# A three-layer field-interaction tower with an MLP on one core: the first two chunks' squares share three banks, the MLP weights' halves move into the last chunk's gap, and layer 1's direct part moves behind step 7's rounding

## The chip, the cores and the metric

One core of a Trainium2 chip runs the whole kernel. The metric is the device time of one execution in microseconds (us), the median over several runs. The kernel before takes 2515.58 us (three runs, 2515.36 to 2515.76).

## What is computed

For 2048 rows, 39 table lookups give x0 (39 fields of 16 values). Three layers follow; each multiplies every field of x0 with every field of its input and contracts the products with a weight tensor:

```python
x0 = inputs; xk = inputs; direct = []
for idx, (W, b) in enumerate(params):
    z = relu(einsum('bhd,bkd,hks->bsd', x0, xk, W) + b[None, :, None])
    if idx != n_layers - 1:
        half = z.shape[1] // 2
        xk = z[:, :half, :]
        direct.append(z[:, half:, :])
    else:
        direct.append(z)
logit = sum(concatenate(direct, axis=1), axis=-1)   # 256 values a row
h = concatenate([logit, dense_ctx], axis=1)
h = maximum(h @ W_top1 + b_top1, 0); h = maximum(h @ W_top2 + b_top2, 0)
y = h @ W_top3
```

## The kernel before

**Tiles, chunks, steps.** The rows are cut into 16 tiles of 128, and the 16 values d of a field into four groups of 4. A tile and a group make a chunk of 512 columns; there are 64 chunks, numbered 0 to 63. Layers 1 and 2 of a chunk are ten steps each. A step multiplies two copies of x0 fields, spread over 128 partitions in `xb`, with the layer's input in PSUM (VectorE, `product`, L705) and contracts the 128x1024 product with two weight tiles. Fp32 steps (kind P in `KIND`) go to TensorE as they are (`plain`, L816, two fp32 matmuls, shown as x4 passes). The other kinds are split: ScalarE rounds the product to fp32r (`round_`, L520), GpSimd (kind G, `low`, L385) or VectorE (kind V, L710) makes the remainder, and TensorE contracts the rounded part with both weight halves `wh` and `wl` (`high`, L826) and the remainder with `wh` one step later (`low`, L836).

**The order in a chunk.** Every engine runs a list written out by hand, 20 places k a chunk, and a step is named by its k. Steps 0 to 5 are the later six of layer 1 of chunk c; steps 6 to 9 are the first four of layer 1 of chunk c+1; steps 10 to 19 are layer 2 of chunk c. When step 5 is contracted, ScalarE takes the group from PSUM: the direct half to `dir0` (`direct1`, L532, at k = `DIRECT1_AT` = 7, ahead of step 7's rounding), then the half that goes on, in two relus (`upper` L523, `lower` L526, at k = 8), which raise `xk2_ready` for VectorE's product of step 10. Chunk 63 has no steps 6 to 9.

**Layer 0** of chunk c+2 runs at the same places, as squares: since x_i x_j is half of (x_i+x_j)² less squares, TensorE transposes x (L792), makes seven tiles of sums (`sums`, L799, one of them small), ScalarE squares them (`square`, L506; the small one in two parts, `rest_squares`, L510 and L512), and TensorE contracts the squares (`contract0`, L804 and L806). All seven use one bank, `aux_ps`. ScalarE's `copy_x` (L501, L502) takes x out of PSUM for this and for the copy that SP writes to DRAM and spreads into `xb` (L316); a spread waits for a number of products.

**The start.** Chunk 0's squares come first, on three banks in turn (`early_ps`). Then chunk 1's squares run, on `aux_ps` alone, with steps 6 to 9 of "chunk -1" (the first four layer-1 steps of chunk 0) between them on all engines. ScalarE then makes chunk 1's direct part and relus, and the loop over tiles begins. GpSimd gathers table rows (L379): 39 for tile 0, then 13 of tile 1 ahead of the first remainders, and in chunk 0 twice the usual number.

**The end.** In chunk 63 SP loads the MLP's first weights into free `xb` space (L352 to L354). ScalarE rounds them at step 13 (`wt1h`, L619; `wx`, L620), into the space of weight tiles 0 to 5 of `wh`, and VectorE makes the low halves at step 15 (L762, L764). Behind step 19, VectorE makes the low parts of both dense halves (L782) and then of four feature blocks (`low_feat`, L776). TensorE starts the MLP (L953, L956) when both dense halves and block 0 are there.

Of the kernel before, what the change touches and what calls it, by code (L numbers as in the profile page):

```python
# [48 lines left out]
DIRECT0_AT, UPPER0_AT, LOWER0_AT, RELU2_AT, DIRECT1_AT, RELU1_AT = 2, 3, 4, 5, 7, 8  # L49
# [82 lines left out]
def build(nc, ids, tables, x0_dram, sel0_d, inc_d, w0a_d, w0b_d, w1_d, w2_d, b_d, dense_d, wt1_d, wx_d, bt1_d, wt2_d, bt2_d,  # L132
          wt3_d, out):
    ctx = ExitStack()
    with ctx:
# [41 lines left out]
        def stage(rows, a, b):  # L177
# [17 lines left out]
        assert SPL[5] < L2  # L195
        wt1h, wt1l = (v[:, 0:4].rearrange("p q j m -> p (q j m)").rearrange("p (t n) -> p t n", n=H1)
                      for v in (wh, wl))
        wx = wh[0:DX, 4:6].rearrange("p q j m -> p (q j m)")


# [6 lines left out]
        early_ps = (ps[:, 6, :], ps[:, 7, :], aux_ps, ps[:, 7, :], aux_ps, ps[:, 7, :], aux_ps)  # L207
# [155 lines left out]
        def _(pool):  # L363
# [64 lines left out]
            early = 13  # L428
            for f in range(early):
                gather(f)  # L430
            for k in range(L1B, L2):
                if KIND[k] == "G":
                    low(0, 0, -1, k)

            def tile(T, ref, fields, first=False, last=False):

                todo = [list(f) for f in fields]
                for c in range(CPT):
                    for k in range(STEPS):
# [5 lines left out]
                        n = GATHERS[c].count(k) * (1 + (first and c == 0))  # L445
# [26 lines left out]
            tile(0, 0, (range(early, cut + late), rest, start), first=True)  # L472
# [9 lines left out]
        def _(act):  # L482
# [57 lines left out]
            for g in range(2):  # L540
                if g:
                    act.wait_ge(rows_written, 16)
                copy_x(0, AUX * g)
                if g:
                    rest_squares(0, 1, AUX + 1)
                for t in range(FULL0):
                    square(0, AUX * g + 2 + t, t, aux_ps if g else early_ps[t + 1])
                    if t == 0 and not g:
                        rest_squares(0, 0, 1, early_ps[0])
                    s = t - (FULL0 - PRE)  # L550
                    if g and 0 <= s < PRE and KIND[L1B + s] != "P":
                        round_(0, 0, -1, L1B + s)
                act.wait_ge(squares_done, g + 1)
                direct0(g)
                act.wait_ge(z0_read, g + 1)
                upper(0, z0_ps[:, g], xk1_upper)
                act.wait_ge(xk1_upper, g + 1)
                lower(0, z0_ps[:, g], xk1_ready)

            def tile(T, ref, first=False, last=False):  # L560
                for c in range(CPT):
                    end = last and c == CPT - 1
                    no0 = last and c >= 2
                    for k in range(STEPS):
                        aux = AUX * (c + 2)
                        if k == DIRECT0_AT and not end and not (first and c == 0):

                            act.wait_ge(squares_done, T * CPT + c + 2)
                            if c == 0:
# [4 lines left out]
                        if k == UPPER0_AT and not end and not (first and c == 0):  # L574
                            act.wait_ge(z0_read, T * CPT + c + 2)
                            upper(0, z0_ps[:, (c + 1) % 2], xk1_upper)
                        if k == LOWER0_AT and not end and not (first and c == 0):
                            act.wait_ge(xk1_upper, T * CPT + c + 2)
                            lower(0, z0_ps[:, (c + 1) % 2], xk1_ready)
# [88 lines left out]
        def _(dve):  # L668
# [52 lines left out]
            rest_low(0, 0, early_ps[0])  # L721
            dve.wait_ge(xk1_ready, 1)
            waiting = None
            for s in range(PRE):
                if s == 1:
                    rest_low(0, 1)
                dve.wait_ge(xb_in[s], 32)
                product(0, 0, -1, L1B + s)
                if waiting:
                    low(*waiting)  # L730
# [4 lines left out]
            def tile(T, ref, first=False, last=False):  # L735
                for c in range(CPT):
                    end = last and c == CPT - 1
                    waiting = None
                    for k in range(STEPS):
                        if (CPT * ref + c, k) not in STEPSET:  # L740
                            if waiting:
                                low(*waiting)
                                waiting = None
                            continue
# [13 lines left out]
                        if end and k == L2 + 5:  # L758

                            dve.wait_ge(mlp_high, 2)  # L760
                            dve.wait_ge(split_done, SPLITS[CHUNKS - 1, L1B - 1])
                            dve.tensor_tensor(wt1l, wt1, wt1h, ALU.subtract).then_inc(mlp_low, 1)  # L762
                            r = slice(2 * GAP, DX)
                            dve.tensor_tensor(wx[r], wx_st[r], wx[r], ALU.subtract).then_inc(mlp_low, 1)  # L764
# [14 lines left out]
            r = slice(GAP, 2 * GAP)  # L779
            for i in range(2):  # L780
# [3 lines left out]
            for s in range(blocks - 1):  # L784
                low_feat(s)
            low_feat(blocks - 1)

        @block.tensor
        def _(pe):
# [84 lines left out]
            transposes(0)  # L874
            pe.wait_ge(aux_read, 1)
            for i, t in enumerate((FULL0, 0, 1)):
                sums(t, early_ps[i])
            for t in range(FULL0):
                pe.wait_ge(aux_read, 2 + t)
                contract0(t, 0, t == 0, False)  # L880
                if t + 2 < FULL0:
                    sums(t + 2, early_ps[t + 3])
            pe.wait_ge(rest_ready, 1)
            contract0(FULL0, 0, False, True)

            transposes(1)
            order = (FULL0, *range(FULL0))
            for i, t in enumerate(order):
                if i == 1:
                    pe.wait_ge(rest_ready, 2)  # L890
                else:
                    pe.wait_ge(aux_read, READS + max(i, 1))
                sums(t)
                if i:
                    contract0(order[i - 1], 1, i == 1, False)
                if i >= T0 - PRE:
                    late = contract(0, 0, -1, L1B + i - (T0 - PRE), late)
            pe.wait_ge(aux_read, 2 * READS)
            contract0(FULL0 - 1, 1, False, True)
# [43 lines left out]
            pe.wait_ge(mlp_low, 2)  # L943
            for s in range(blocks + 2):
                if s < blocks:
                    if s == 0:
                        pe.wait_ge(dense_low, 2)
                    pe.wait_ge(feat_low, s + 1)
                    for m in range(H1 // 128):
# [4 lines left out]
                        for t in range(2):  # L954
                            for w, x in ((wt1h, Ph), (wt1l, Ph), (wt1h, Pl)):
                                i = pe.matmul(o_, w[:, t, ms], x[:, feat_slot(s), t, :], start=False, stop=t == 1 and x is Pl)  # L956
# [77 lines left out]
```

## Time and profile before

| | |
|---|---|
| median of three runs | 2515.58 us |
| the profiled execution | 2515.79 us, span 2514.0 us |
| TensorE busy | 2454.0 us, 98% of the span |
| VectorE, ScalarE, GpSimd busy | 86%, 65%, 74% |
| mean granted TensorE clock | 0.994 of full |
| chain that ended last | TensorE 90%, GpSimd 3%, VectorE, ScalarE and issue 2% each |

The busy share is a mean over stages; the stages that the change touches are short, so they are read from windows of the trace, the chain of waits and the order of instructions in time. A row's first number is its start from the beginning of the span.

### The profile page before, as it was taken

Reading aid. Unit: us, or ns where it says so; the run is one execution under the profiler, and the core shown is the slowest. Engines: PE = TensorE matmul, PEld = TensorE weight load, DVE = VectorE, ACT = ScalarE, POOL = GpSimd, SP = SyncE. Lnnn points to the kernel's source line nnn. Section 1 sums busy time; section 2 is a strip of 40 time slices with the busy share of each in tenths; the row PEclk is TensorE's granted clock in tenths of the full one; section 3 lists DMA queues with packets and bytes.
Section 4 is the critical chain, followed back from the end, with each engine's and each line's share of the span. In section 5 each row is a group of like instructions: output and inputs, shape, how many; then the busy total and the mean of one; then the engine's idle time right before and its main releaser. Section 6 shows DMA issues by size and latency. Waiting matters only on the chain.

```text
span 2514.0 us, 32633 instructions
## 1 busy us (share of the span) xinstructions
PE 2454.0 (98%) x8726; PEld 1608.1 (64%) x8726; DVE 2156.4 (86%) x1873; ACT 1644.2 (65%) x2120; POOL 1869.6 (74%) x1269
## 2 busy tenths in 40 slices
PE   5799999999999999999999999999999999999989
PEld 2466666666666666666666666666666666666655
DVE  1499899999989999999999999899999999999980
ACT  1566676767667676766767676676767667676653
POOL 6588778777877878787787778788787887865550
PEclk9899999999999999999999999999999999999999
DMA  2676667667757766866776676577667667766730
GB/s 73 136 161 149 136 148 169 134 135 163 153 124 154 157 137 136 171 142 136 152 162 137 135 167 148 122 161 155 136 140 171 139 135 156 159 135 133 169 83 0
DMA packets 214716, 352.60 MB, mean 140 GB/s; under 512 B 34382, under 2 KB 47566, under 8 KB 214588
## 3 DMA queue, kind: packets, MB, share of 16 engines
q1 hardware_dynamic: 194717, 347.07, 62.6%
q0 software_dynamic: 19968, 5.15, 2.2%
q8 instruction: 15, 0.25, 0.0%
q14 instruction: 16, 0.13, 0.0%
HBM read 346.97 MB, written 5.12 MB: 140 GB/s over the span
## 4 chain that ended last, share of the span: by engine, by line
PE 90%; POOL 3%; DVE 2%; issue 2%; ACT 2%; DMA 0%; ACTq 0%; DVEq 0%; POOLq 0%
PE ps L826 32%; PE ps L816 21%; PE ps L836 17%; PE ps L804 13%; PE ps L799 4%; POOL emb L379 2%; POOL Pl L385 1%; PE ps L964 1%; PE ps L792 1%; ACT Ph L520 1%; DVE P L705 1%; PE ps L956 1%; DVE ps L705 1%; DVE Pl L710 1%; PE ps L806 1%
## 5 line engine op out<-in xcount | busy, mean ns | idle before, releaser
L385 POOL TENSOR_TENSOR Pl<-P,Ph 128x1024 fp32r<-128x1024 f32 x448 | 1072.7, 2396 | 402.5 <-ACT Ph L520 399.9
L705 DVE TENSOR_TENSOR P<-xb,ps 128x1024 f32<-128x1024 f32 x768 | 924.2, 1210 | 6.7 <-ACT ps L526 5.0
L826 PE MATMUL ps<-Ph,wh 128*128 128x512 f32 x1920 | 879.1, 458 | 10.0 <-ACT Ph L520 9.9
L710 DVE TENSOR_TENSOR Pl<-ps,Ph 128x1024 fp32r<-128x1024 f32 x512 | 626.9, 1224 | 210.0 <-ACT Ph L520 197.7
L520 ACT ACTIVATE Ph<-P 128x1024 fp32r<-128x1024 f32 x448 | 473.8, 1058 | 404.9 <-DVE P L705 390.8
L379 POOL DMA_INDIRECT emb<-tbl_in,idx x624 | 599.5, 961 | 169.6 <-issue 137.3
L836 PE MATMUL ps<-Pl,wh 128*128 128x512 f32 x1920 | 701.1, 446 | 9.9 <-POOL Pl L385 9.9
L826 PE MATMUL ps<-Ph,wl 128*128 128x512 f32 x1792 | 705.3, 394 | 0.0
L520 ACT ACTIVATE Ph<-ps 128x1024 fp32r<-128x1024 f32 x512 | 522.9, 1021 | 228.2 <-DVE ps L705 224.0
L705 DVE TENSOR_TENSOR ps<-xb,ps 128x1024 f32<-128x1024 f32 x512 | 627.2, 1225 | 20.7 <-ACT ps L526 8.5
L816 PE MATMUL ps<-P,wp 128*128 128x512 f32 x1280 | 603.4, 593 | 3.5 <-DVE P L705 3.5
L826 PEld LDWEIGHTS ps<-Ph,wh 128*128 128x128 f32 x1920 | 362.4, 189 | 212.1 <-ACT Ph L520 73.7
L836 PEld LDWEIGHTS ps<-Pl,wh 128*128 128x128 f32 x1920 | 361.0, 188 | 195.2 <-issue 121.3
L826 PEld LDWEIGHTS ps<-Ph,wl 128*128 128x128 f32 x1792 | 338.6, 189 | 121.6 <-issue 61.2
L804 PE MATMUL ps<-sq,w 128*128 128x512 f32 x768 | 395.8, 597 | 0.3 <-ACT sq L506 0.3
L816 PEld LDWEIGHTS ps<-P,wp 128*128 128x128 f32 x1280 | 242.6, 190 | 210.3 <-issue 188.4
L506 ACT ACTIVATE sq<-ps 128x512 f32<-128x512 f32 x384 | 224.8, 585 | 20.1 <-PE ps L799 19.8
L799 PE MATMUL ps<-x,sel 78*128 78x512 f32 (+1 forms) x448 | 207.2, 463 | 6.1 <-ACT x L502 3.9
L804 PEld LDWEIGHTS ps<-sq,w 128*128 128x128 f32 x768 | 145.4, 190 | 35.5 <-ACT sq L506 2.6
L409 POOL TENSOR_TENSOR dir<-dir 128x512 f32<-128x512 f32 (+1 forms) x128 | 150.1, 1173 | 5.6 <-ACT dir L535 4.9
L799 PEld LDWEIGHTS ps<-x,sel 78*128 78x128 f32 (+1 forms) x448 | 82.4, 184 | 40.8 <-issue 16.2
L532 ACT ACTIVATE dir<-ps,bias 64x512 f32<-64x512 f32 x64 | 43.6, 682 | 99.0 <-PE ps L836 99.0
(67 smaller groups left out, 856.3 us busy)
## 6 DMA issues: line engine op xcount, KB each, us to landing
xb<-x_dram SPq DMA_DIRECT2D x1280, 256.0 KB, 8.7
emb<-tbl_in,idx POOLq DMA_INDIRECT x624
x_dram<-rows_sb SPq DMA_DIRECT2D x64, 78.0 KB
xb<-w_in SPq DMA_DIRECT2D x15, 128.0 KB
xb<-wt_in SPq DMA_DIRECT2D x2, 512.0 KB, 4.2
xb<-dense_in SPq DMA_DIRECT2D x1, 768.0 KB, 5.1
wp<-w_in SPq DMA_DIRECT2D x5, 128.0 KB
xb<-w0a_in SPq DMA_DIRECT2D x1, 448.0 KB
```

What stands on the lines that cost most here:

```text
L379: pool.indirect_dma_start(emb[:, f, :], None, tables[f], bass.IndirectOffsetOnAxis(ap=idx[:, f:f + 1], axis=0))\
L385: pool.tensor_tensor(Pl[:, h_slot(ref, c, k)], P[:, p_slot(ref, c, k)], Ph[:, h_slot(ref, c, k)], ALU.subtract).then_inc(low_pool, 1)
L409: pool.tensor_tensor(o_, x, y, ALU.add).then_inc(done, 1)
L506: act.activation(sq[:, t % 2, :], bank, ACT.Square).then_inc(aux_read, 1)
L520: act.activation(Ph[:, h_slot(ref, c, k)], p, ACT.Copy).then_inc(rounded, 1)
L705: dve.tensor_tensor(p, xb[:, x], xk.unsqueeze(1).broadcast_to([128, 2, N]), ALU.mult)\
L710: dve.tensor_tensor(Pl[:, h_slot(ref, c, k)], p_ps, Ph[:, h_slot(ref, c, k)], ALU.subtract)\
L799: pe.matmul(bank[0:r], sel[:, t, 0:r], x2[:, :], start=True, stop=True)\
L804: m = pe.matmul(z0_ps[:, bank], w0[:, t, :], sq[:, t % 2, :], start=start, stop=stop)
L816: m = pe.matmul(z_of(c, k), wp[:, PLAIN.index(k), j, :], P[:, p_slot(ref, c, k), j, :], start=k in (L1B, L2) and j == 0, stop=stop and j == 1)
L826: pe.matmul(z_of(c, k), w[:, q, j, :], Ph[:, h_slot(ref, c, k), j, :], start=k in (L1B, L2) and i + j == 0, stop=False)
L836: m = pe.matmul(z_of(c, k), wh[:, q, j, :], Pl[:, h_slot(ref, c, k), j, :], start=False, stop=stop and j == 1)
```

## The change

Three parts.

- **First two chunks.** The squares of chunk 1 get three banks too (banks 2 and 1 and `aux_ps`), and both chunks run one loop on TensorE. ScalarE rounds steps 6 and 7 first, then makes the small squares and squares 0 and 1, rounds step 8, and makes the other squares. TensorE puts steps 6 to 9 ahead of the contractions of squares 0 to 3. Chunk 1's direct part and relus move from the start to k = 2 to 4 of chunk 0. VectorE makes all four products before chunk 1's small remainder. GpSimd makes 14 gathers, step 7's remainder, then 4 more, and 13 in chunk 0 instead of 18.
- **MLP weight halves.** The rounded halves are made at k = 6 of chunk 63, in two pieces into weight tiles 0, 4, 5 and 6 of `wh` (4 to 6 belong to steps 6 to 8, which chunk 63 does not have), with `wx` in `emb_h`; the low halves at k = 9 on VectorE. VectorE makes dense half 0, block 0, then dense half 1; TensorE waits for dense half 1 only at block 2.
- **Direct part of layer 1.** `DIRECT1_AT` goes from 7 to 8, so step 7's rounding stands ahead of it.

```diff
-DIRECT0_AT, UPPER0_AT, LOWER0_AT, RELU2_AT, DIRECT1_AT, RELU1_AT = 2, 3, 4, 5, 7, 8
+DIRECT0_AT, UPPER0_AT, LOWER0_AT, RELU2_AT, DIRECT1_AT, RELU1_AT = 2, 3, 4, 5, 8, 8
...
+        W1_SLOTS = (0, 4, 5, 6)
+        W1_PARTS = ((slice(0, 1), slice(0, 256)), (slice(4, 7), slice(256, 1024)))
+        wx = emb_h[0:DX, :, :].rearrange("p f d -> p (f d)")[:, 0:H1]
...
-        early_ps = (ps[:, 6, :], ps[:, 7, :], aux_ps, ps[:, 7, :], aux_ps, ps[:, 7, :], aux_ps)
+        early_ps = [(ps[:, 6, :], ps[:, 7, :], aux_ps, ps[:, 7, :], aux_ps, ps[:, 7, :], aux_ps),
+                    (ps[:, 2, :], ps[:, 1, :], aux_ps, ps[:, 1, :], aux_ps, ps[:, 1, :], aux_ps)]
...
-            early = 13
+            early, early2 = 14, 18
             for f in range(early):
                 gather(f)
             for k in range(L1B, L2):
                 if KIND[k] == "G":
                     low(0, 0, -1, k)
+            for f in range(early, early2):
+                gather(f)
...
+            act.wait_ge(rows_written, 16)
+            copy_x(0, AUX)
+            for k in range(L1B, L2):
+                if KIND[k] != "P":
+                    round_(0, 0, -1, k)
+                if k == L1B + 1:
+                    rest_squares(0, 1, AUX + 1, early_ps[1][0])
+                    for t in range(2):
+                        square(0, AUX + 2 + t, t, early_ps[1][t + 1])
+            for t in range(2, FULL0):
+                square(0, AUX + 2 + t, t, early_ps[1][t + 1])
...
-                        if end and k == L2 + 3:
+                        if end and k == L1B:
 
                             act.wait_ge(mlp_in, 3 * 16)
-                            act.wait_ge(split_done, SPLITS[CHUNKS - 1, L1B - 1])
-                            act.activation(wt1h, wt1, ACT.Copy).then_inc(mlp_high, 1)
+                            act.wait_ge(emb_low, TILES)
                             act.activation(wx, wx_st, ACT.Copy).then_inc(mlp_high, 1)
+                            act.wait_ge(split_done, SPLITS[CHUNKS - 1, 0])
+                            for slots, cols in W1_PARTS:
+                                act.activation(wt1_cols(wh, slots), wt1_flat[:, cols], ACT.Copy).then_inc(mlp_high, 1)
...
+            low_dense(0)
+            low_feat(0)
+            low_dense(1)
+            for s in range(1, blocks):
                 low_feat(s)
...
+            for g in range(2):
+                transposes(g)
+                pe.wait_ge(aux_read, READS * g + 1)
+                for i, t in enumerate((FULL0, 0, 1)):
+                    sums(t, early_ps[g][i])
+                for t in range(FULL0):
+                    if g and t < PRE:
+                        late = contract(0, 0, -1, L1B + t, late)
+                    pe.wait_ge(aux_read, READS * g + 2 + t)
+                    contract0(t, g, t == 0, False)
+                    if t + 2 < FULL0:
+                        sums(t + 2, early_ps[g][t + 3])
+                pe.wait_ge(rest_ready, g + 1)
+                contract0(FULL0, g, False, True)
```

TensorE at the start of chunk 1's squares, before (the first row is the small tile's sum, L806 its contraction, L804 that of square 0):

```order
L799 MATMUL ps<-x,sel 76x512 [waits aux_read]
L799 MATMUL ps<-x,sel 128x512 [waits rest_ready]
L806 MATMUL ps<-sqx,w0x 128x512
L799 MATMUL ps<-x,sel 128x512 [waits aux_read]
L804 MATMUL ps<-sq,w 128x512
```

and now (L824 is a sum, L851 the rounded part of step 6, L829 the contraction of square 0):

```order
L824 MATMUL ps<-x,sel 76x512 [waits aux_read]
L824 MATMUL ps<-x,sel 128x512 x2
L851 MATMUL ps<-Ph,wh 128x512 [waits rounded]
L851 MATMUL ps<-Ph,wl 128x512
L851 MATMUL ps<-Ph,wh 128x512
L851 MATMUL ps<-Ph,wl 128x512
L829 MATMUL ps<-sq,w 128x512 [waits aux_read]
L824 MATMUL ps<-x,sel 128x512
```

Three sums now stand together, and a step's matmuls stand between them and the first contraction, which comes before the fourth sum.

ScalarE in chunk 62, steps 6 to 8, before (L532 is the direct part, L523 and L526 the relus, the three L520 the roundings of steps 6, 7 and 8):

```order
L520 ACTIVATE Ph<-ps 128x1024 [waits split_done,products]
L532 ACTIVATE dir<-ps,bias 64x512 [waits split_done,plain_done]
L520 ACTIVATE Ph<-P 128x1024 [waits split_done,products]
L523 ACTIVATE ps<-ps,bias 64x512 [waits z1_read]
L526 ACTIVATE ps<-ps,bias 64x512 [waits xk2_upper]
L520 ACTIVATE Ph<-ps 128x1024 [waits split_done,products]
```

and now (L532 is the rounding, L544 the direct part):

```order
L532 ACTIVATE Ph<-ps 128x1024 [waits split_done,products]
L532 ACTIVATE Ph<-P 128x1024 [waits split_done,products]
L544 ACTIVATE dir<-ps,bias 64x512 [waits split_done,plain_done]
L535 ACTIVATE ps<-ps,bias 64x512 [waits z1_read]
L538 ACTIVATE ps<-ps,bias 64x512 [waits xk2_upper]
L532 ACTIVATE Ph<-ps 128x1024 [waits split_done,products]
```

Step 7's rounding changed places with the direct part; the two relus follow the direct part at once.

VectorE in chunk 63 around steps 14 to 16, before (L762 and L764 are the low halves of the MLP weights):

```order
L705 TENSOR_TENSOR ps<-xb,ps 128x1024 [waits low_dve]
L705 TENSOR_TENSOR P<-xb,ps 128x1024 [waits plain_done]
L710 TENSOR_TENSOR Pl<-ps,Ph 128x1024 [waits rounded]
L762 TENSOR_TENSOR wl<-xb,wh 128x1024 [waits split_done,mlp_high]
L764 TENSOR_TENSOR wh<-xb,wh 32x512
L705 TENSOR_TENSOR ps<-xb,ps 128x1024 [waits low_dve]
```

and now, between steps 5 and 10 (the first row is step 5's product, the last step 10's):

```order
L723 TENSOR_TENSOR P<-xb,ps 128x1024 [waits plain_done,xb_in_13]
L742 TENSOR_TENSOR emb_h<-xb,emb_h 32x512 [waits mlp_high]
L745 TENSOR_TENSOR wl<-xb,wh 128x256 [waits mlp_high]
L745 TENSOR_TENSOR wl<-xb,wh 128x768 [waits mlp_high]
L723 TENSOR_TENSOR P<-xb,ps 128x1024 [waits low_pool,xk2_ready]
```

The subtractions left the row of steps in layer 2 and stand ahead of the product that waits for the relus.

## Rows read from the trace of the kernel before

**Rows 1.** Busy time by stretch: from:to, us, each engine's busy time, clock, DMA.

```profile
100.00:145.00 45.00, 40.33 (x139) 26.31 (x139) 37.05 (x33) 28.00 (x37) 36.11 (x26) 0.96 0.78 165
145.00:2380.00 2235.00, 2229.17 (x8038) 1479.16 (x8039) 2032.61 (x1766) 1530.92 (x1977) 1734.97 (x1162) 1.00 0.68 147
2380.00:2450.00 70.00, 59.54 (x201) 38.20 (x199) 62.55 (x54) 40.01 (x45) 36.81 (x19) 0.95 0.37 92
```

**Rows 2.** Chain that ended last, 77 to 154 us: start, us, what.

```profile
77.19 0.47 PE ps L799
...
80.45 0.61 ACT sq L506
...
93.97 0.23 PE ps L799
94.21 0.86 PE ps L804 x2
95.07 1.72 PE ps L816 x4
96.78 0.46 PE ps L836 x2
...
153.86 0.93 PE ps L826 x4
```

**Rows 3.** Busy time by stretch again, start; the clock stands ahead of the DMA share.

```profile
68.20:74.50 6.30, 6.29 (x19) 2.98 (x17) 0.00 (x0) 2.80 (x5) 4.78 (x6) 0.95 1.06 221
77.20:86.10 8.90, 6.67 (x11) 2.86 (x11) 2.50 (x4) 3.85 (x6) 1.39 (x2) 0.62 0.61 133
...
113.40:116.60 3.20, 3.18 (x6) 1.85 (x7) 1.63 (x2) 1.81 (x3) 1.93 (x3) 0.50 0.16 29
```

**Rows 4.** Instructions in order of time, TensorE, chunks 0 and 1 (in brackets: idle before).

```profile
113.42 1.22 PE L836 MATMUL ps<-Pl,wh 128*128 128x512 f32 x2 [2.34 <-POOL Pl L385]
...
124.46 1.02 PE L816 MATMUL ps<-P,wp 128*128 128x512 f32 x2
...
145.15 0.72 PE L836 MATMUL ps<-Pl,wh 128*128 128x512 f32 x2 [0.70 <-POOL Pl L385]
```

**Rows 5.** Instructions in order of time, VectorE, the first product and step 9 of chunk 0.

```profile
76.17 1.23 DVE L705 TENSOR_TENSOR ps<-xb,ps 128x1024 f32<-128x1024 f32 x1 [8.51 <-ACT ps L526]
...
114.64 1.22 DVE L705 TENSOR_TENSOR P<-xb,ps 128x1024 f32<-128x1024 f32 x1 [0.84 <-DMA xb<-x_dram]
```

**Rows 6.** The same, VectorE and ScalarE, chunk 62, steps 7 and 8.

```profile
2387.43 1.21 DVE L705 TENSOR_TENSOR P<-xb,ps 128x1024 f32<-128x1024 f32 x1
...
2390.03 0.68 ACT L532 ACTIVATE dir<-ps,bias 64x512 f32<-64x512 f32 x1 [1.46 <-PE ps L836]
2390.74 1.06 ACT L520 ACTIVATE Ph<-P 128x1024 fp32r<-128x1024 f32 x1
...
2394.12 1.22 DVE L710 TENSOR_TENSOR Pl<-ps,Ph 128x1024 fp32r<-128x1024 f32 x1 [1.84 <-ACT Ph L520]
```

**Rows 7.** SP's queue, the page's transfers (last: us to landing), and chunk 63's gap.

```profile
2411.61 0.50 SPq L354 DMA_DIRECT2D xb<-wx_in  x1
...
xb<-wx_in SPq DMA_DIRECT2D x1, 192.0 KB, 4.8
...
2424.05 0.68 ACT L532 ACTIVATE dir<-ps,bias 64x512 f32<-64x512 f32 x1 [3.54 <-PE ps L836]
...
2426.13 2.35 DVE L705 TENSOR_TENSOR P<-xb,ps 128x1024 f32<-128x1024 f32 x2 [4.97 <-ACT ps L526]
```

**Rows 8.** Instructions in order of time, VectorE and TensorE, into the MLP.

```profile
2435.43 1.31 DVE L762 TENSOR_TENSOR wl<-xb,wh 128x1024 fp32r<-128x1024 f32 x1
2436.77 1.67 DVE L764 TENSOR_TENSOR wh<-xb,wh 32x512 fp32r<-32x512 f32 x1
...
2446.84 1.21 DVE L782 TENSOR_TENSOR sel<-xb,sel 32x1024 fp32r<-32x1024 f32 x1
...
2449.45 0.47 PE L953 MATMUL ps<-Ph,wh 96*128 96x512 f32 x1 [0.47 <-DVE Pl L776]
```

More of the change, by code:

```diff
@@ L444, in tile @@
                         part = min(c, 1) if (c, k) < NEXT_IDS_AT else 2
-                        n = GATHERS[c].count(k) * (1 + (first and c == 0))
+                        n = GATHERS[c].count(k) + (first and c == 0 and k in FOLD1_AT)
                         for f in todo[part][:n]:
@@ L471, in _ @@
             start, middle, rest = range(0, cut), range(cut, cut + late), range(cut + late, NF)
-            tile(0, 0, (range(early, cut + late), rest, start), first=True)
+            assert cut + late - early2 == len(GATHERS[0]) + len(FOLD1_AT)
+            tile(0, 0, (range(early2, cut + late), rest, start), first=True)
             with pool.Fori(1, TILES - 2) as T:
@@ L539, in _ @@
             full_emb(0)
[L540 to L558, printed above, removed]
+            copy_x(0, 0)
+            square(0, 2, 0, early_ps[0][1])
+            rest_squares(0, 0, 1, early_ps[0][0])
+            for t in range(1, FULL0):
+                square(0, 2 + t, t, early_ps[0][t + 1])
+            act.wait_ge(squares_done, 1)
+            direct0(0)
+            act.wait_ge(z0_read, 1)
+            upper(0, z0_ps[:, 0], xk1_upper)
+            act.wait_ge(xk1_upper, 1)
+            lower(0, z0_ps[:, 0], xk1_ready)
+            act.wait_ge(rows_written, 16)
[9 more added lines that the diff above has]
+                square(0, AUX + 2 + t, t, early_ps[1][t + 1])
             def tile(T, ref, first=False, last=False):
@@ L565, in tile @@
                         aux = AUX * (c + 2)
-                        if k == DIRECT0_AT and not end and not (first and c == 0):
+                        if k == DIRECT0_AT and not end:
                             act.wait_ge(squares_done, T * CPT + c + 2)
-                            if c == 0:
+                            if c == 0 and not first:
                                 act.wait_ge(folds0, FOLDS * T)
@@ L573, in tile @@
                             direct0(c + 1)
-                        if k == UPPER0_AT and not end and not (first and c == 0):
+                        if k == UPPER0_AT and not end:
                             act.wait_ge(z0_read, T * CPT + c + 2)
                             upper(0, z0_ps[:, (c + 1) % 2], xk1_upper)
-                        if k == LOWER0_AT and not end and not (first and c == 0):
+                        if k == LOWER0_AT and not end:
                             act.wait_ge(xk1_upper, T * CPT + c + 2)
@@ L743, in tile @@
                                 waiting = None
+                            if k == L2 - 1:
+                                low_weights()
                             continue
@@ L757, in tile @@
                             rest_low(T, c + 2)
[L758 to L764, printed above, removed]
                     if waiting:
@@ L776, in low_feat, with low_dense @@
                 dve.tensor_tensor(Pl[:, feat_slot(s)], feat_block(s), Ph[:, feat_slot(s)], ALU.subtract).then_inc(feat_low, 1)
-            r = slice(GAP, 2 * GAP)
-            for i in range(2):
+            def low_dense(i):
+                r = slice(GAP, 2 * GAP)
                 dve.wait_ge(dense_high, i + 1)
@@ L873, in _ @@
             late = None
[L874 to L899, printed above, removed]
+            for g in range(2):
[12 more added lines that the diff above has]
+                contract0(FULL0, g, False, True)
             assert not late
@@ L954, in _ @@
                         for t in range(2):
-                            for w, x in ((wt1h, Ph), (wt1l, Ph), (wt1h, Pl)):
-                                i = pe.matmul(o_, w[:, t, ms], x[:, feat_slot(s), t, :], start=False, stop=t == 1 and x is Pl)
+                            for w, x in ((wh, Ph), (wl, Ph), (wh, Pl)):
+                                i = pe.matmul(o_, wt1_part(w, t, m), x[:, feat_slot(s), t, :], start=False, stop=t == 1 and x is Pl)
                         i.then_inc(m1_ready, 1)
```

32 lines of the change are left out of this document (20 added, 12 removed).

## Prediction

> **What bounds the kernel now.** I read the busy time by stage first [rows 1]: from 145 to 2380 us TensorE is busy for 2229.2 of 2235.0 us at full clock. In that stretch only less TensorE work could help, and the change removes none. What is left lies outside: TensorE is idle for 4.7 of the 45 us from 100 to 145 and for 10.5 of the 70 us from 2380 to 2450, and it starts late. So the sum is made for the start, the hand-over at the end of layer 1, and the entry into the MLP.
>
> The chain of waits of the start [rows 2] then shows what chunk 1's squares are: one bank, so sum on TensorE, square on ScalarE, next sum, in turn. The reader is to see the prices there: a sum 0.23, the contraction of a square 0.86, the four plain passes 1.72, the rounded part of a step 0.93 and its remainder 0.46. The windows [rows 3] show the granted clock: 0.62 in chunk 1's first 9 us (a mix of 1.2 and 2.4 GHz), 0.95 late in chunk 0's three-bank squares.
>
> **The start, step by step.** x for chunk 1 is ready at the same time as before, so TensorE's first sum stays at 77.19 [rows 2]. From there to the plain passes of step 10 of chunk 0, before at 124.46 [rows 4], I list its work at full clock. Chunk 1: seven sums 1.6, six contractions 5.2, the small last one 0.2, three rounded parts 2.8 and three remainders 1.4 (steps 6 to 8), plain passes of step 9 1.7: 12.9 us. Then four transposes, which I take like two sums, 0.5. Then steps 0 to 9 of chunk 0: seven rounded parts 6.5, seven remainders 3.2, three plain 5.2, four sums 0.9, and three contractions for chunk 2, 2.6: 18.4. Together 31.8, against 47.3 between the two marks before.
>
> Two things are added. First a wait: the product of step 6 ends at 76.17 + 1.23 = 77.40 [rows 5]; ScalarE then rounds steps 6 and 7 (1.06 each at most [rows 6]), makes the two small squares and square 0 (0.6 each [rows 2], less with overlap) and is there at about 81.3. TensorE, with three sums and step 6 at half rate, is free at about 80.4 (77.19 + 3 x 0.46 + 1.86): 0.9 us idle. Second the clock: it was low until about 86 before [rows 3]. If it again comes back then, four sums, two rounded parts, a remainder and a contraction (0.9 + 1.9 + 0.5 + 0.9 = 4.1) take that much longer. 31.8 + 0.9 + 4.1 = 36.8, so step 10 starts at about 114.0: **10.5 us earlier**. The bounds are 13.0 (full clock at once, when TensorE would be free at 78.8 and wait 2.5: 34.3) and 1.7 (all 12.9 slow: 45.6).
>
> Behind that mark one wait of 0.70 at 145.15 [rows 4] was for GpSimd's backlog of doubled gathers. Five gathers are taken out of chunk 0 and made earlier, where GpSimd is idle waiting for roundings; three instead of six now stand between its remainders of steps 0 and 4, and the six are what the 2.34 us wait at 113.42 [rows 4] and the low clock behind it (0.50 for 3.2 us [rows 3]) came from, both already inside the two marks above. Behind the second mark I take **0.7** more, bounds 0 and 0.7. If the four extra gathers were late, the remainder of step 0 would be, but nearly all of chunk 1's list, 12.9 us, lies between step 7's remainder and step 0's rounding. On SP the spreads keep their order and are released by earlier products, so they go out earlier.
>
> **The hand-over.** In chunk 62 TensorE has no layer-0 work left and VectorE sets the pace. Before, the direct part waited for TensorE until 2390.03, step 7's rounding came behind it at 2390.74, then the two relus and step 8's rounding, for which VectorE waited 1.84 [rows 6]. Step 7's product had ended at 2387.43 + 1.21 = 2388.64 [rows 6], so its rounding now runs in the wait and 1.06 less a seam goes: **1.0**. VectorE has no other wait until the gap, so all behind it shifts. In the 62 chunks before, TensorE is full and the same microsecond is worth nothing. Bounds 0 and 1.06.
>
> **The MLP halves.** VectorE's gap ahead of step 10 of the last chunk is 4.97 us, to 2426.13, and ScalarE waits 3.54 us until 2424.05 [rows 7]. Three copies and three subtractions go there. The copies are one of 128x1024 cut in two, like a rounding (1.06 [rows 6]), and one of 96x512, like a square (0.61 [rows 2]): 1.7 together, or 2.7 if each piece cost a whole rounding. They start behind the last instruction of the row before, 3.5 us ahead of 2424.05, so they fit. The last of the three weight transfers goes out at 2411.61 and takes 4.8 [rows 7], so it has landed by 2416.5. The subtractions: no row has 128x256 or 128x768; below, the old 1.31 shared out and half as much for the small one, 2.0; above, 1.31 for each piece and 1.67 for the small one [rows 8], 4.3 in all. Even that fits in 4.97, barely. I take them at **nothing**. If the cover failed, what is late next is xk2 of the last chunk, one for one.
>
> Where they stood, 1.31 + 1.67 = **3.0** go from VectorE between steps 15 and 16 [rows 8], on the path. Then VectorE makes dense half 0, block 0, and only then dense half 1 (1.2 [rows 8]). Not all of the 1.2 counts: ScalarE must round step 18, copy both dense halves and round block 0, four of about 1.0, while VectorE does step 19, step 18's remainder and a dense half, 3.5. So block 0 waits 0.5, and **0.7** is left; bounds 0 and 1.2. TensorE waited 0.47 at 2449.45 for that block [rows 8], and what it waits for in the steps before are products that move with VectorE; so the MLP starts 4.7 us sooner with the hand-over, and from there its list is the old one.
>
> **Sum.** 10.5 + 0.7 + 1.0 + 3.0 + 0.7 = 15.9. The profiled execution is 2515.79 (span 2514.0 and 1.8 around it), 0.2 above the median of the runs, 2515.58. Taken from that median, the forecast is 2515.6 - 15.9 = **2499.7**.
>
> **Rivals.** *The clock does not come back in chunk 1's stage* (chance 0.16). All 12.9 us run at half rate, 8.8 more than forecast: 2508.5. For it: the single-bank stage had 0.62, and my list has a gap at 81. Against: chunk 0's squares, on three banks already, had 6.29 of 6.30 us busy and 0.95 [rows 3]. The Trainium skill, TensorE: Matmul & The Clock Gate, in the section on psum-queue depth-cycling, tells of a kernel that went round PSUM banks, paused briefly between groups of matmuls, and so swung between the two clocks; by that rule this rival would be the outcome. The trace of the three-bank squares does not agree with it.
>
> *Transfers pace chunk 0* (0.10). VectorE waited for transfers of chunk 1's x in steps 7 and 9 already, the last until 114.64 [rows 5]. If that landing does not move, step 9's product ends at 115.9, where TensorE could use it at 111.0 (114.0 less step 9's plain passes, a remainder and a contraction): 4.9 lost, 2504.6. Against: the spread is released by earlier products, which move by more than that.
>
> *The direct part becomes late in every chunk* (0.02), slower than before. If step 7's product came later than TensorE's end of the group, the direct part would stand behind its rounding and the relus come up to 0.68 later, in 62 chunks where TensorE has no slack: 42 us, 2541.9. The point is the order of these two: in chunk 62 the product was there 1.4 us before (2388.64 and 2390.03 [rows 6]).
>
> *The halves miss the gap* (0.02). The copies wait for the landing, and the direct part stands behind them on ScalarE. It decides when they end after 2424.05, which takes a landing some 5 us later than shown; from there a microsecond late costs one. With 1 to 4 us late that is 2501 to 2504.
>
> **Numbers.** The forecast has 0.68. Gathers that stall on GpSimd, which I put behind most of the 5.8 us that TensorE is idle in the middle [rows 1], can move: 0 to about 6 either way, a chance of 0.02 for more harm than that. The forecast's own range is 2496 to 2504; with the clock rival and the stalls it is 2494 to 2509, which leaves out the slow case and the ends of the others. 0.2% is 5.0 us. All cases but the slow one and parts of the others lie over 5 us faster: 0.94; same 0.03; slower 0.03.
>
> **What would show it.** Right: first sum of chunk 1 near 77.2, the group of squares done near 95 instead of 98, step 10's plain passes near 114, no TensorE wait over 0.5 us from there to 145; VectorE's three new subtractions inside the gap of the last chunk and no longer between steps 15 and 16; the MLP's first matmul near 2433.6 (2449.45 less 15.9). Wrong: a granted clock of 0.5 from 86 to 95, a VectorE wait on a transfer of over 2 us before 115, or a gap ahead of step 10 that ends with a subtraction instead of the relu.

## The result, and the profile after

The changed kernel takes 2487.13 us (median of four runs, 2485.94 to 2488.50); the kernel before, run beside it on the same chip, 2515.67 (four runs). The ratio is 0.9886, 95% interval 0.9871 to 0.9901. So 28.5 us are gone where 15.9 were forecast, and the time lies below the range. The profiled execution is 2488.50 us with a span of 2486.7, so 27.3 us of the span are to be found. (In after, L851 is the rounded part, L861 the remainder, L841 the plain passes, L829 a square's contraction, L824 a sum, L532 the rounding and L544 the direct part.)

The marks of the prediction cut the span in four. TensorE in order of time, after: the transposes and the first sums of chunk 1, the only wait behind its first sum, and step 10's plain passes of chunk 0 (last row).

```profile
75.59 0.60 PE L817 MATMUL ps<-ident,emb 128*78 128x128 f32 x4
78.89 1.56 PE L824 MATMUL ps<-x,sel 78*76 78x512 f32 x3 [2.69 <-ACT x L514]
...
82.95 2.08 PE L829 MATMUL ps<-sq,w 128*128 128x512 f32 x2 [0.66 <-ACT sq L518]
...
116.27 1.88 PE L841 MATMUL ps<-P,wp 128*128 128x512 f32 x4
```

ScalarE in order of time, after: the direct parts of chunks 62 and 63, and the copies of the MLP weights (L635, L638) in the gap.

```profile
2367.40 0.68 ACT L544 ACTIVATE dir<-ps,bias 64x512 f32<-64x512 f32 x1 [0.90 <-PE ps L861]
...
2396.82 0.62 ACT L635 ACTIVATE emb_h<-xb 96x512 fp32r<-96x512 f32 x1
2397.34 1.14 ACT L638 ACTIVATE wh<-xb 128x256 fp32r<-128x256 f32 x2
2400.44 0.68 ACT L544 ACTIVATE dir<-ps,bias 64x512 f32<-64x512 f32 x1 [1.95 <-PE ps L861]
```

VectorE in order of time, after: the subtractions in the gap, step 10's product, and the entry into the MLP (L804 the dense halves, L798 the blocks).

```profile
2397.60 1.77 DVE L742 TENSOR_TENSOR emb_h<-xb,emb_h 32x512 fp32r<-32x512 f32 x1
2399.40 1.29 DVE L745 TENSOR_TENSOR wl<-xb,wh 128x256 fp32r<-128x256 f32 x2
2402.51 2.35 DVE L723 TENSOR_TENSOR P<-xb,ps 128x1024 f32<-128x1024 f32 x2 [1.82 <-ACT ps L538]
...
2419.11 1.22 DVE L804 TENSOR_TENSOR Ph<-xb,Ph 32x1024 fp32r<-32x1024 f32 x1
2420.75 1.22 DVE L798 TENSOR_TENSOR Pl<-feat,Ph 128x1024 fp32r<-128x1024 f32 x1 [0.43 <-ACT Ph L656]
2422.00 1.22 DVE L804 TENSOR_TENSOR sel<-xb,sel 32x1024 fp32r<-32x1024 f32 x1
```

TensorE's first matmul of the MLP, after:

```profile
2422.12 0.47 PE L965 MATMUL ps<-Ph,emb_h 96*128 96x512 f32 x1 [0.40 <-DVE Pl L798]
```

Read against the rows of before:

| stretch | before | after | gone | forecast |
|---|---|---|---|---|
| start to step 10 of chunk 0 [rows 4] | 124.46 | 116.27 | 8.2 | 10.5 |
| from there to the direct part of chunk 62 [rows 6] | 2265.57 | 2251.13 | 14.4 | 0.7 |
| to step 10's product of chunk 63 [rows 7] | 36.10 | 35.11 | 1.0 | 1.0 |
| to the MLP's first matmul [rows 8] | 23.32 | 19.61 | 3.7 | 3.7 |

The end came out as worked. The start gave 2.3 less. The 62 chunks in the middle, which I had called full, gave 14.4.

Busy time by stage, before, and then the same stretch after. The columns are as in [rows 1], the third and fourth numbers being TensorE's matmuls and its weight loads with their counts.

```profile
145.00:2300.00 2155.00, 2149.17 (x7749) 1425.80 (x7750) 1959.02 (x1702) 1477.45 (x1909) 1693.00 (x1140) 1.00 0.68 147
```

```profile
145.00:2300.00 2155.00, 2151.04 (x7802) 1446.55 (x7802) 1972.79 (x1714) 1507.66 (x1922) 1696.57 (x1141) 1.00 0.70 148
```

The matmul row reads 99.7% busy before and 99.8% after, so it seems to say that nothing was to be had. Yet 52 more loads and 53 more matmuls fit into the same 2155 us: the time was inside the busy row. The waits of the weight loads (engine PEld) name it. Columns: line and what it waited for, us in total, times, longest. Before, 145 to 2300 us:

```profile
PEld ps L826 <- ACT Ph L520: 55.4, 130, 0.6
```

After:

```profile
PEld ps L851 <- ACT Ph L532: 0.2, 1, 0.2
```

About two loads a chunk waited for a rounding before, and one in all after. One chunk of before shows what such a wait does. ScalarE in order of time, before (L532 is here the direct part, L520 the roundings of steps 7 and 8):

```profile
998.10 0.68 ACT L532 ACTIVATE dir<-ps,bias 64x512 f32<-64x512 f32 x1 [1.53 <-PE ps L836]
998.80 1.06 ACT L520 ACTIVATE Ph<-P 128x1024 fp32r<-128x1024 f32 x1
...
1001.16 1.00 ACT L520 ACTIVATE Ph<-ps 128x1024 fp32r<-128x1024 f32 x1
```

The weight loads, same chunk:

```profile
999.92 0.19 PEld L826 LDWEIGHTS ps<-Ph,wh 128*128 128x128 f32 x1 [0.28 <-ACT Ph L520]
...
1002.22 0.19 PEld L826 LDWEIGHTS ps<-Ph,wh 128*128 128x128 f32 x1 [0.62 <-ACT Ph L520]
```

The matmuls, same chunk:

```profile
999.68 0.39 PE L799 MATMUL ps<-x,sel 78*128 78x512 f32 x1
999.92 0.50 PE L826 MATMUL ps<-Ph,wh 128*128 128x512 f32 x1
1000.26 0.40 PE L826 MATMUL ps<-Ph,wl 128*128 128x512 f32 x1
1000.49 0.39 PE L826 MATMUL ps<-Ph,wh 128*128 128x512 f32 x1
...
1001.41 1.02 PE L804 MATMUL ps<-sq,w 128*128 128x512 f32 x2
1002.22 0.50 PE L826 MATMUL ps<-Ph,wh 128*128 128x512 f32 x1
1002.56 0.39 PE L826 MATMUL ps<-Ph,wl 128*128 128x512 f32 x1
```

Step 7's rounding ends at 999.86 and the load starts at 999.92, together with its matmul. The next matmul starts 0.34 later, where the others follow at 0.23: 0.11 us lost. No idle time shows, since each matmul's modelled end (0.39 or more behind its start) reaches past the next one's start. Step 8's load at 1002.22 also starts together with its matmul, behind the contraction of a square. After, the same places read (TensorE in order of time):

```profile
1019.96 0.40 PE L824 MATMUL ps<-x,sel 78*128 78x512 f32 x1
1020.19 0.40 PE L851 MATMUL ps<-Ph,wh 128*128 128x512 f32 x1
1020.43 0.40 PE L851 MATMUL ps<-Ph,wl 128*128 128x512 f32 x1
...
1021.57 1.02 PE L829 MATMUL ps<-sq,w 128*128 128x512 f32 x2
...
1022.67 0.40 PE L851 MATMUL ps<-Ph,wl 128*128 128x512 f32 x1
```

Step 7's second matmul now follows its first at 0.24. From the contraction's start to step 8's second matmul it takes 1.10 us, and before it took 1.15 (1001.41 to 1002.56), so step 8's wait cost 0.05. Step 7's rounding is now done 2.4 us ahead of its matmul (ScalarE in order of time, after):

```profile
1016.70 1.05 ACT L532 ACTIVATE Ph<-P 128x1024 fp32r<-128x1024 f32 x1
1018.38 0.68 ACT L544 ACTIVATE dir<-ps,bias 64x512 f32<-64x512 f32 x1 [0.63 <-PE ps L861]
...
1020.45 1.03 ACT L532 ACTIVATE Ph<-ps 128x1024 fp32r<-128x1024 f32 x1
```

The rounding fits into the time in which ScalarE waits for the group to end; behind the direct part, the relus and step 8's rounding then come a microsecond sooner. TensorE's list between the two marks is the same 8150 matmuls in both traces, so they can be laid side by side. In the median of the chunks, before loses 0.11 us at step 7's first load, 0.05 at step 8's, and 0.02 or so spread over the others: 0.19 a chunk, 11.5 us in 62 chunks.

The Trainium skill says in Perfetto Trace Analysis, section Identifying the Most-Contended Engine, that the matmul row's busy share tells little of how near TensorE is to its limit, and that the rate of useful arithmetic and the busy share of the weight loads should be read in its place. This trace agrees as far as the loads go: their busy time rises by 1.5%, the matmuls' by 0.1%, and the stretch between the two marks is 0.64% shorter.

### The profile page after: what moved, and what is told of

Read it like the earlier page. It is cut to its first block, busy times and chain, and to the rows that moved or that the text cites. A ratio compares the mean times of both kernels' runs of the same rounds, so it can differ in the third digit from the quotient of the medians.

```text
span 2486.7 us, 32634 instructions
## 1 busy us (share of the span) xinstructions
PE 2440.8 (98%) x8726; PEld 1619.9 (65%) x8726; DVE 2158.6 (87%) x1874; ACT 1664.6 (67%) x2121; POOL 1867.3 (75%) x1269
## 4 chain that ended last, share of the span: by engine, by line
PE 92%; POOL 2%; DVE 2%; issue 2%; ACT 1%; DMA 0%; ACTq 0%; DVEq 0%; POOLq 0%
PE ps L851 33%; PE ps L841 21%; PE ps L861 17%; PE ps L829 13%; PE ps L824 4%; POOL emb L388 2%; PE ps L976 1%; PE ps L817 1%; PE ps L968 1%; DVE P L723 1%; DVE ps L723 1%; ACT Ph L532 1%; DVE Pl L728 1%; PE ps L831 1%; POOL Pl L394 0%
## 5 line engine op out<-in xcount | busy, mean ns | idle before, releaser
L851 PE MATMUL ps<-Ph,wh 128*128 128x512 f32 x1920 | 890.1, 464 | 2.3 <-ACT Ph L532 2.1
L532 ACT ACTIVATE Ph<-P 128x1024 fp32r<-128x1024 f32 x448 | 473.0, 1056 | 404.1 <-DVE P L723 394.2
L861 PE MATMUL ps<-Pl,wh 128*128 128x512 f32 x1920 | 701.3, 446 | 4.8 <-POOL Pl L394 4.8
L851 PE MATMUL ps<-Ph,wl 128*128 128x512 f32 x1792 | 705.3, 394 | 0.0
L532 ACT ACTIVATE Ph<-ps 128x1024 fp32r<-128x1024 f32 x512 | 523.2, 1022 | 125.1 <-DVE ps L723 78.3
L841 PE MATMUL ps<-P,wp 128*128 128x512 f32 x1280 | 603.1, 593 | 3.5 <-DVE P L723 3.5
L861 PEld LDWEIGHTS ps<-Pl,wh 128*128 128x128 f32 x1920 | 361.3, 188 | 187.9 <-issue 121.5
L851 PEld LDWEIGHTS ps<-Ph,wh 128*128 128x128 f32 x1920 | 363.0, 189 | 165.1 <-issue 89.7
L851 PEld LDWEIGHTS ps<-Ph,wl 128*128 128x128 f32 x1792 | 339.3, 189 | 137.3 <-issue 74.7
L829 PE MATMUL ps<-sq,w 128*128 128x512 f32 x768 | 396.1, 598 | 0.9 <-ACT sq L518 0.9
L841 PEld LDWEIGHTS ps<-P,wp 128*128 128x128 f32 x1280 | 242.8, 190 | 209.6 <-issue 188.2
L824 PE MATMUL ps<-x,sel 78*128 78x512 f32 (+1 forms) x448 | 209.0, 468 | 3.9 <-ACT x L514 3.9
L829 PEld LDWEIGHTS ps<-sq,w 128*128 128x128 f32 x768 | 145.3, 190 | 37.9 <-ACT sq L518 4.4
L824 PEld LDWEIGHTS ps<-x,sel 78*128 78x128 f32 (+1 forms) x448 | 83.0, 186 | 38.4 <-issue 18.1
L535 ACT ACTIVATE ps<-ps,bias 64x512 f32<-64x512 f32 x128 | 83.5, 652 | 4.2
```

The lines of the kernel that those rows point to most:

```text
L532: act.activation(Ph[:, h_slot(ref, c, k)], p, ACT.Copy).then_inc(rounded, 1)
L824: pe.matmul(bank[0:r], sel[:, t, 0:r], x2[:, :], start=True, stop=True)\
L829: m = pe.matmul(z0_ps[:, bank], w0[:, t, :], sq[:, t % 2, :], start=start, stop=stop)
L841: m = pe.matmul(z_of(c, k), wp[:, PLAIN.index(k), j, :], P[:, p_slot(ref, c, k), j, :], start=k in (L1B, L2) and j == 0, stop=stop and j == 1)
L851: pe.matmul(z_of(c, k), w[:, q, j, :], Ph[:, h_slot(ref, c, k), j, :], start=k in (L1B, L2) and i + j == 0, stop=False)
L861: m = pe.matmul(z_of(c, k), wh[:, q, j, :], Pl[:, h_slot(ref, c, k), j, :], start=False, stop=stop and j == 1)
```

## The experiments

The theories that the quoted expectations name: **W**, the waits of the weight loads cost time in every chunk and the swap of the direct part and step 7's rounding ends them; **S**, the swap is worth the hand-over alone and the excess lies in the start; **G**, GpSimd's stalls happened to be shorter. Later ones are on the start: whether TensorE's idle time there holds the clock down.

The readings that the verdicts rest on, from each profile, in one table: the start of step 10's plain passes of chunk 0, the start of the direct part of chunk 62, the time between them, and TensorE's waits in 145 to 2330 us (weight loads for ScalarE's rounding, with their number, and matmuls for GpSimd's remainder).

| kernel | step 10 | direct part | between | loads | GpSimd |
|---|---|---|---|---|---|
| before | 124.46 | 2390.03 | 2265.57 | 56.3 (132) | 6.4 |
| MLP part alone | 126.72 | 2389.48 | 2262.76 | 57.1 (134) | 5.9 |
| start alone | 114.26 | 2378.27 | 2264.01 | 55.8 (130) | 6.0 |
| after, swap undone | 116.47 | 2381.09 | 2264.62 | 55.1 (129) | 6.2 |
| swap alone | 127.09 | 2379.51 | 2252.42 | 0.5 (2) | 3.8 |
| after | 116.27 | 2367.40 | 2251.13 | 0.2 (1) | 4.0 |
| after, rounding behind the upper relu | 114.74 | 2414.85 | 2300.11 | 69.9 (117) | 5.9 |
| after, longer warm-up | 113.71 | 2366.48 | 2252.77 | 0.2 (1) | 4.3 |
| filled start | 112.18 | 2363.55 | 2251.37 | none | 4.1 |
| filled start, later relus | 112.13 | 2360.56 | 2248.43 | none | 2.9 |

**1. The swap alone**, in the kernel before:

```diff
-... DIRECT1_AT, RELU1_AT = 2, 3, 4, 5, 7, 8
+... DIRECT1_AT, RELU1_AT = 2, 3, 4, 5, 8, 8
```

> The kernel before with the direct part behind step 7's rounding, and nothing else. Theory W (weight loads): in every chunk before, ScalarE's row of direct part and rounding of step 7 ends after TensorE wants to load that step's rounded product as weights, and the row up to step 8's rounding likewise; each late load costs about 0.1 us that the busy time does not show. The trace of before has 55.4 us of such load waits in 130 places from 145 to 2300, that of the change 0.2. The middle between step 10 of chunk 0 and the hand-over became 14.8 shorter, of which 0.7 was the wait at 145 and 1.7 GpSimd stalls; 12.4 over 62 chunks is 0.20 each. So W expects 12.4 plus the hand-over's 1.0 here: 2502.2, and hardly any load wait on a rounding. Rival S (start): the earlier start gives ScalarE a lead, and that took the load waits away; then this kernel has the waits still and gains only the hand-over's 1.0: 2514.6. Rival G: the middle was shortened by GpSimd stalls that fell elsewhere; then 2513 to 2515 with the load waits as before.

Measured: 2501.22 us (2500.36 to 2504.28) beside 2515.88 of before; ratio 0.9946 (0.9929 to 0.9963). That one number moves 14.7 us, and the load waits go from 130 to 2:

```profile
PEld ps L826 <- ACT Ph L520: 0.5, 2, 0.2
```

W holds, S and G fall: with the start and the MLP as before, about half of the whole gain is there. In its profile (the slowest of its four runs) the middle is 13.2 shorter, 2.6 of it in TensorE's waits for GpSimd, and the hand-over 1.0 shorter; its start is 2.6 longer for a reason that experiment 3 shows.

**2. The change without the swap** (the same line set back to 7, 8 in the changed kernel).

> The changed kernel with the direct part back ahead of step 7's rounding. Theory W: the load waits come back, 12.4 plus 1.0 lost: 2500.5. Rival S: the lead of the start is still there, the load waits stay away: 2488.1. Rival G: 2488 to 2490.

Measured: 2501.39 us (2499.26 to 2503.19), ratio 0.9945 (0.9928 to 0.9962). The load waits are back:

```profile
PEld ps L851 <- ACT Ph L532: 54.1, 127, 0.6
```

So the swap is worth about 14 us on either side, and the rest of the change about 14 as well.

**3. The start alone**: both chunks on three banks, the new order on all engines and the gathers, in the kernel before.

```diff
-        early_ps = (ps[:, 6, :], ps[:, 7, :], aux_ps, ps[:, 7, :], aux_ps, ps[:, 7, :], aux_ps)
+        early_ps = [(ps[:, 6, :], ps[:, 7, :], aux_ps, ps[:, 7, :], aux_ps, ps[:, 7, :], aux_ps),
+                    (ps[:, 2, :], ps[:, 1, :], aux_ps, ps[:, 1, :], aux_ps, ps[:, 1, :], aux_ps)]
...
+            early, early2 = 14, 18
```

> The kernel before with the new start alone. Theory W: step 10 of chunk 0 about 8 us sooner than 124.46 and the 0.7 at 145: 2507.0, with the load waits as before. Rival S: the load waits go as well: 2494.5. If the start's size hangs on when the clock comes back in the squares, the runs should spread by about 2 us, as those of the changed kernel did (2485.9 to 2488.5).

Measured: 2503.86 us (2502.49 to 2504.51), ratio 0.9956 (0.994 to 0.9973): 12.0 us, 3 more than expected. In its profile the first mark is 10.2 us earlier than before, close to the 10.5 of the prediction, against 8.2 in after. The stages say why. Before, the columns as above, the clock ahead of the DMA share:

```profile
68.00:70.00 2.00, 2.00 (x6) 1.05 (x5) 0.00 (x0) 0.74 (x2) 1.70 (x2) 0.78 1.03 226
```

The start alone:

```profile
68.00:70.00 2.00, 2.00 (x6) 1.16 (x5) 0.00 (x0) 0.60 (x1) 1.58 (x2) 0.72 0.92 238
```

After:

```profile
68.00:70.00 2.00, 2.00 (x5) 1.01 (x3) 0.00 (x0) 0.60 (x1) 1.48 (x2) 0.50 1.01 250
70.00:72.40 2.40, 2.40 (x5) 1.19 (x4) 0.00 (x0) 0.60 (x1) 1.79 (x3) 0.56 1.08 219
...
87.00:100.00 13.00, 13.00 (x42) 7.58 (x41) 4.31 (x4) 5.59 (x9) 4.00 (x4) 0.92 0.94 188
```

The same squares of chunk 0, on the same three banks, ran at 2.4 GHz from about 69 us in two of these profiles and from about 72 in the third. What follows them (the transposes of chunk 1, and with them x and the first sum) is 1.7 us later there.

The swap alone and the MLP part alone have the start of before, and in their profiles the clock came back at about 72 as well. The swap alone, the same stage:

```profile
70.00:72.40 2.40, 2.40 (x5) 1.21 (x4) 0.00 (x0) 0.60 (x1) 1.79 (x3) 0.53 1.02 226
```

Its step 10 of chunk 0 (TensorE in order of time):

```profile
127.09 1.88 PE L816 MATMUL ps<-P,wp 128*128 128x512 f32 x4
```

With the clock back at 72 in both, the new start is thus 10.8 us earlier (127.09 to 116.27), or 10.5 against the MLP part alone; with the clock back at 69 in both it is 10.2.

**4. The MLP part alone**: the weights' halves in the gap and the dense half behind block 0, in the kernel before.

```diff
-                        if end and k == L2 + 3:
+                        if end and k == L1B:
...
+            low_dense(0)
+            low_feat(0)
+            low_dense(1)
```

> The kernel before with the MLP weight halves in the gap and dense half 1 behind block 0, alone. All theories: 3.0 plus 0.7 shorter: 2511.9, with the first matmul of the MLP 3.7 sooner than 2449.45.

Measured: 2511.92 us (ten runs, 2508.81 to 2514.37), ratio 0.9986 (0.9977 to 0.9996), as expected: 4.0 us. The three parts together, 14.7 + 12.0 + 4.0 = 30.7, cannot be told, within their intervals, from the 28.5 of the whole change.

**5. The other side**: the direct part and the upper relu ahead of step 7's rounding, so that this rounding comes later still.

```diff
-... RELU2_AT, DIRECT1_AT, RELU1_AT = 2, 3, 4, 5, 8, 8
+... RELU2_AT, DIRECT1_AT, UPPER1_AT, RELU1_AT = 2, 3, 4, 5, 7, 7, 8
...
-                        if k == RELU1_AT:
+                        if k == UPPER1_AT:
                             act.wait_ge(z1_read, T * CPT + c + 1)
                             upper(1, z1_ps[:, c % 2], xk2_upper)
+                        if k == RELU1_AT:
                             act.wait_ge(xk2_upper, T * CPT + c + 1)
```

> The changed kernel with the direct part and the first relu ahead of step 7's rounding, the second relu behind it: the rounding is 0.69 later than in the kernel before, step 8's as late as there. Theory W: TensorE's step 7 then starts 0.69 later in every chunk on top of the 0.11 lost there before, and step 8 no longer waits; 0.80 in place of none, 62 times, 49.6, and 1.0 of the hand-over: about 2537, with TensorE waits on the rounding of 0.5 to 0.7 us in nearly every chunk. If late loads cost only what fits under the matmul before (a cap near 0.1 each), 2500 to 2505.

Measured: 2538.08 us (2536.97 and 2539.19), ratio 1.0086 (1.0066 to 1.0106). The waits of matmuls and of loads, 145 to 2300 us:

```profile
PE ps L852 <- ACT Ph L532: 30.1, 57, 0.6
...
PEld ps L852 <- ACT Ph L532: 68.7, 115, 1.0
```

Where a load waits up to 1.0 us, the modelled end of the matmul ahead no longer covers it: 57 of the waits show as TensorE's idle time, 30.1 us. So the place of one rounding on ScalarE sets TensorE's time: against after, 14 us are lost with the rounding behind the direct part (experiment 2), and 51 with it behind the upper relu as well.

**6. A longer warm-up** (WARM 44 instead of 36 in after), so that TensorE's idle time ahead of the first transposes falls from 7.5 to 0.8 us.

> The changed kernel with 44 instead of 36 warming matmuls, which fill 6.9 of the 7.5 us that TensorE is idle ahead of the first transposes. The start's size hangs on when the clock is back at 2.4 GHz in chunk 0's squares: at about 72 in the changed kernel's profile, at 69 in the one before. Clock theory: with the clock high from the start, x of chunk 1 comes 2 to 4 sooner than 78.9 and the runs spread less: 2483 to 2485. If the squares are paced by ScalarE anyway: 2486 to 2487.

Measured: 2487.45 us (2483.11 to 2487.60), ratio 0.9879 (0.9862 to 0.9895): no gain against after. Its stages in the start:

```profile
63.50:64.40 0.90, 0.81 (x3) 0.44 (x3) 0.00 (x0) 0.12 (x2) 0.59 (x2) 1.00 0.33 84
64.40:66.00 1.60, 1.14 (x3) 0.53 (x3) 0.00 (x0) 1.57 (x4) 1.30 (x2) 0.54 0.18 13
...
68.00:70.00 2.00, 2.00 (x4) 1.01 (x3) 0.00 (x0) 0.46 (x2) 1.69 (x2) 0.50 1.06 214
70.00:72.40 2.40, 2.40 (x6) 1.11 (x5) 0.00 (x0) 0.83 (x2) 1.79 (x3) 0.72 1.06 213
```

The transposes now ran at the full clock, and then it fell to 1.2 GHz all the same, as the first squares began. In this profile step 10 of chunk 0 did come 2.6 us earlier than in after, but the middle was 1.6 longer: behind a wait for GpSimd the granted clock was 0.74 from 1562 to 1575 us, where after has 0.87, and 0.13 of 13 us is 1.7. That low clock differs between profiles of kernels whose middle is the same, so what the warm-up is worth in the median stays open.

**7. The start filled**: that warm-up, three matmuls whose result nobody reads ahead of chunk 1's sums, and square 0 ahead of step 7's rounding. Of the three edits only the warm-up was tried alone (experiment 6).

```diff
+                if k == L1B:
+                    square(0, AUX + 2, 0, early_ps[1][1])
...
+                for i in range(3 * g):
+                    pe.matmul(z1_ps[:, 0], wp[:, 0, 0, :], wp[:, 0:2].rearrange("p q j m -> p (q j m)"), start=True, stop=True)
```

> The same, with three more matmuls that nobody reads in TensorE's 2.7 us idle ahead of chunk 1's sums, and square 0 ahead of step 7's rounding, so that TensorE does not wait for it. Clock theory: chunk 1's stage, 18.7 us from its first sum to the transposes of chunk 2 in the changed kernel, goes to about 13.5: 2478 to 2480 with the gain of the run before it. If the clock falls all the same, 2483 to 2485.

Measured: 2484.42 us (2483.90 to 2485.03) beside 2516.76 of before, ratio 0.9872 (0.9856 to 0.9889): 2.7 us below after, with intervals that overlap, and 4 to 6 short of what was expected. The clock was 1.00 in the whole of chunk 1's stage, whose last contraction started at 91.06 instead of 96.76. But step 10 of chunk 0 came only 4.1 us earlier than in after. The chain that ended last says what took the place:

```profile
93.67 1.24 DVE ps L724
94.93 0.57 SPq L325
...
95.54 6.35 DMA xb<-x_dram
101.92 1.23 DVE P L724
...
107.41 1.19 PE ps L852 x4
```

A product releases a spread of chunk 1's x, and the next steps wait for it to land.

**8. The filled start with later relus** (in addition RELU1_AT 9, the relus behind step 8's rounding).

```diff
-... DIRECT1_AT, RELU1_AT = 2, 3, 4, 5, 8, 8
+... DIRECT1_AT, RELU1_AT = 2, 3, 4, 5, 8, 9
```

> The same, with the two relus of layer 1 behind step 8's rounding. Theory W: still no load wait on a rounding in the middle; in chunk 62 VectorE makes step 8's remainder while the relus run, so the hand-over (direct part of chunk 62 to step 10's product, 4.3 us in the changed kernel) is about 1.2 shorter: 2477 to 2479.

Measured: 2479.88 us (2478.60 to 2480.56), ratio 0.9853 (0.9836 to 0.9869), the best here: 36.9 us below before, and 0.9 above the expected 2477 to 2479. From the direct part of chunk 62 to step 10's product of chunk 63 it is 34.0 instead of 35.1, and the middle is 2.7 shorter than in after: 1.1 of it are TensorE's waits for GpSimd, and the rest is the clock behind such a wait, which is 1.00 from 1562 to 1575 us where after has 0.87. Whether the later relus brought these about was not tried.

## Why the prediction was wrong, point by point

**The sentence that failed** is "In the 62 chunks before, TensorE is full and the same microsecond is worth nothing", and the reading behind it, "In that stretch only less TensorE work could help". I took a busy matmul row for an engine without slack. In its place the runs show that step 7's and step 8's first weight load waited for ScalarE in every chunk, that these waits cost 0.11 and 0.05 us inside the busy row, and that the swap ended them. Alone it gains 14.7 us, of which 1.0 is the hand-over. The middle of after is 14.4 us shorter: 2.4 of it are TensorE's waits for GpSimd (6.4 to 4.0, my 0.7 among them), and the other 12.0 are 0.19 in each of 62 chunks. That the waits for GpSimd also fell, by 2 us or more in all kernels that keep the swap, is seen in the table; why was not tried. The profile of before had the answer in a view that I did not read, the waits of the weight loads.

**The start, 10.5 forecast, 8.2 in the profile of after.** The list of TensorE's work was right: from the first sum of chunk 1 to the mark it took 37.4 us (78.89 to 116.27) where I had 36.8. Where the clock returned at the same time in both profiles, the mark moved by 10.2 to 10.8 (experiment 3). The 8.2 compares a profile of before that had the early return with one of after that had the late one. What did not hold in after was "x for chunk 1 is ready at the same time as before, so TensorE's first sum stays at 77.19": the clock's return in chunk 0's squares differs from execution to execution, I had one of them, and the first sum came at 78.89. The wait that I put at 0.9 us was 0.66, at 82.95, and there was no other up to 145. The low clock lasted to about 89 instead of 86. What makes the clock return at 69 or at 72 stays open.

**The hand-over, 1.0, and the MLP's start, 3.7**, came out at 1.0 and 3.7. The halves cost nothing as argued: the copies took 0.62 + 1.14 = 1.8 (1.7 forecast), the subtractions 1.77 + 1.29 = 3.1 (bounds 2.0 and 4.3), and the product behind them still waits 1.82 us for the relu, not for them. Block 0 waited 0.43 where I had 0.5, and TensorE 0.40.

**The rivals.** *The clock does not come back* was wrong for the change: 0.55 from 78 to 87, then 0.92 and 1.00. The clock is nonetheless a large part of this stage: with 1.00 in experiment 7, its last contraction starts 5.7 us sooner, 0.9 of it from an earlier first sum. The Trainium skill, TensorE: Matmul & The Clock Gate, section A second HAM failure mode: psum-queue depth-cycling, tells of a kernel that cycled through PSUM banks with short idle times and whose clock swung; in after, the clock rose once in chunk 1's three-bank stage and stayed, so the trace does not agree with that as a rule for this stage. That kernel's clock swung, where my rival had it stay low throughout. *Transfers pace chunk 0* did not happen in after; it did as soon as the stage got faster, in experiments 7 and 8, with 6.4 to 7.5 us of a transfer in the chain. *The direct part late in every chunk* did not happen: at 1018.38 ScalarE was there 0.63 us before TensorE had ended the group, with step 7's rounding done. No run built it; experiment 5 delays the rounding and not the direct part, so its 2538.1 does not test my 2541.9. *The halves miss the gap* did not happen.

**The range** reached down to 2494 on GpSimd's stalls alone. It had no term for the roundings in the middle, because I counted ScalarE's order there as free.

## What to carry to other kernels

A matmul row that is 99.7% busy says only that the modelled ends touch; whether the engine is full is read from the starts of neighbouring matmuls (0.34 beside 0.23) and from what the weight loads wait for. A loss of 0.19 us that is written once and run 62 times was worth as much here as the whole new start, so ask of each instruction that moves in the loop who waits for its result, also on engines with time to spare. And a stage that shows only one execution's clock should get both values in the range.

## What the runs showed of the hardware beyond expectation

- A weight load that started only with its matmul delayed the next matmul by 0.11 us at step 7 (0.34 instead of 0.23) and cost 0.05 at step 8, behind a contraction, with no idle time in the matmul row. Without these waits the middle was 0.19 us a chunk shorter.
- With warming matmuls to within 0.8 us of the work (experiment 6), TensorE's clock was 1.00 from 63.5 to 64.4 us, 0.54 in the next 1.60, of which the matmul row was busy for 1.14, and still 0.50 from 68 to 70 with the row busy for 2.00 of 2.00. Chunk 0's squares regained the full clock between 69 and 72 us in different profiles of the same instructions.
- VectorE's 32x512 subtraction took 1.77 us, while the two that together cover 128x1024 took 1.29. Half the columns on a quarter of the partitions cost more; why was not tried.
